# Audio tower on eight cores: expert weights split in pieces, head reordered, one-hots of the second pair of rows made on ScalarE

## The chip, the cores and the metric

One Trainium2 chip, all eight cores, each with four of the 32 batch rows. The metric is device microseconds of the slowest core. The median of the three runs shown before the change is 110.07 us.

## The reference, cut to what matters

```
x: (32, 375, 64)
h = top half (187) of the 375 tokens by score, in order of score, times sigmoid(score)
h = h + attention(layernorm(h))      # 8 heads of width 8, cosine logits * scale + a bias by log-distance
                                     # from a small MLP, softmax, projection
h = h + ffn(layernorm(h))            # layernorm, router, top 2 of 8 experts,
                                     # gelu(xn @ W1[e] + b1[e]) @ W2[e] + b2[e], weighted sum
```

The top half is not taken by a sort. The rank of each token is the number of tokens with a higher score; a one-hot matrix (token by rank) with the gate as its nonzero value, multiplied by the tokens, both orders and gates them.

## The kernel before, in words

Every engine has its own program, written out by hand; semaphores join them, and nothing reorders an engine's work. A wait at the head of an engine therefore holds all that stands behind it. No planner sets the order; the lists of calls at the end of each engine's block do.

**Selection.** A row's 375 tokens lie on 125 partitions in 3 columns. VectorE (DVE) counts the ranks of a column in one instruction (`rank_column`, L743) and makes its one-hot (`place_column`, L750: `place == rank`, times `gate`). TensorE (PE) multiplies the one-hots by the tokens (`gather`, L1213), and ScalarE (ACT) copies the selected tokens out of PSUM (`gathered_tokens`, L425). This is done row by row: rows 0 and 1 are the first pair, rows 2 and 3 the second.

**Attention.** For each row the normalised tokens give queries, keys and values (L1236). ACT squares them (L463), DVE and ACT work out the lengths (`len_step`, `len_roots`), DVE scales (`scale_heads`, L834), and ACT and DVE (GpSimd, POOL, for rows 1 to 3) split the result in a high and a low fp16 part in `stack` (L479, L486, L844, L351). PE turns the heads (`transpose_heads`, L1255); ACT and DVE copy them out (`queries_turned` L492, `keys_turned` L500, `transposed_keys` L857). Then come eight steps of `row_max` on PE (L1275 adds the bias, L1277 the product), each reduced by `split_max` on DVE (L864). After four of them PE turns the queries with their maxima (`queries_less_max`, L1285), ACT copies them (L505), and eight steps of `logits` (L1301 the bias, L1305 the product) follow, each read by `exps` on ACT (L512). `weigh` (L1321), `outputs_back` (L1330), `divide`, `normed_outputs` (L1337), `project` (L1344) and `add_attention` end a row. PE's program interleaves the `row_max` steps of row b+1 with the `logits` of row b. `row_max` n waits for `split_max` n-2, and `queries_less_max` for four or eight of them.

**keep_awake** (L1404) are PE multiplications whose results are not used. They stand between the steps of the head and in front of the first `logits`.

**Experts.** W1 is used as the sum of two fp16 parts. ACT makes the high parts of W1, of the router's weight and of b2 (`high_weights`, L565 to L567) behind `exps(2, 4)`; DVE makes the low parts (`low_weights`, L996 and L997, over all eight experts in one instruction) and the rows of b2 (`bias_rows`, L1003 and L1005) between `split_max(3, 1)` and `split_max(3, 2)`. One semaphore, `experts_ready`, counts all of it to 4, and PE waits for 4 just before `route(0)`.

The order of the head on DVE and PE around the change:

```
DVE: gates_open(2, 2); rank_column(3, 0); place_column(2, 0..2); len_step(0, 0); len_step(0, 1)
     rank_column(3, 1); rank_column(3, 2); newton steps; scale_heads(0); place_column(3, 0)
     low_parts(0); place_column(3, 1); place_column(3, 2); scale_heads(1); moments(2)
     transposed_keys(0, 0..1); moments(3); ln_step(1, 0); split_max(0, 0); ...
PE:  queries_keys_values(1); keep_awake(4); gather(2); keep_awake(46); gather(3); keep_awake(2)
     transpose_heads(0); keep_awake(12); row_max(0, 0); keep_awake(4); row_max(0, 1); ...
```

Of the kernel before, what the change touches and what calls it, by code (L numbers as in the profile page):

```python
# [17 lines left out]
E, HID = 8, 128  # L18
# [58 lines left out]
def passed(eng, sem, value):  # L77

    if value > 0:
        eng.wait_ge(sem, value)  # L80
# [8 lines left out]
def audio_tower(nc, x, small, weights, row_params, experts, w1_twice, w2_rows, b2_twice, rel_log, out):  # L89
# [7 lines left out]
    with ctx:  # L97
        def sb(name, shape, dt=f32):
            return ctx.enter_context(nc.sbuf_tensor(name, shape, dt))
# [4 lines left out]
        def sem(name):  # L104
# [40 lines left out]
        rank = sb("rank", [TP, B, TC])  # L145
        onehot = sb("onehot", [TP, B, TC, LQ])

        stats = sb("stats", [HALF, 2 * B, 6])
# [92 lines left out]
            gelu_done y_ready y_read y_sum y_out h_copied y_last out_done half_ready half_weighed  # L241
            c_small c_weights c_rows m2b_scaled t1_act kT_zero low0_done sooner_done spare""".split()
        S = {n: sem(n) for n in names}
# [9 lines left out]
         half_ready, half_weighed, c_small, c_weights, c_rows, m2b_scaled, t1_act, kT_zero, low0_done,  # L253
         sooner_done, spare) = [S[n] for n in names]
        gates = (gates0, gates1, gates2)
# [124 lines left out]
        def _(act):  # L380
# [72 lines left out]
            def normed_tokens(g):  # L453
# [4 lines left out]
                                     ACT.Copy).then_inc(xnT_out, 1)  # L458

            def squares(b):  # L460
                act.wait_ge(qkv_ready, b + 1)
                pv = qkv_at[b][0:HALF, 0:6 * C].rearrange("p (t f) -> p t f", t=2)
                nc.scalar.activation(sq[:, b, :, :], pv[:, :, 0:2 * C], ACT.Square).then_inc(sq_done, 1)  # L463
# [98 lines left out]
            def high_weights():  # L562

                act.wait_ge(c_moe, 16 * 3)
                nc.scalar.activation(w1s[:, :, 0, :], w1raw[:, :, :], ACT.Copy, scale=WSCALE)  # L565
                nc.scalar.activation(wrs[:, 0, :], wr_raw, ACT.Copy, scale=WSCALE)
                nc.scalar.activation(b2hi[:, :], b2raw[:, :], ACT.Copy).then_inc(experts_ready, 1)  # L567

# [13 lines left out]
            gate_exps(2, 2)  # L582
            normed_tokens(0)
            squares(0)
            squares(1)
            queries_keys_values(0)
            queries_keys_values(1)
            len_roots(0)
            gathered_tokens(2)
            high_parts(0)  # L590
            repeated_parts(0)
            gathered_tokens(3)
            queries_turned(0)
            keys_turned(0)
            ln_roots(1)
            high_parts(1)
            repeated_parts(1)

            queries_less_max(0, 0)
# [3 lines left out]
            exps(0, 1)  # L603
            normed_tokens(1)
            exps(0, 2)
            queries_less_max(0, 1)
            exps(0, 3)
            exps(0, 4)
# [10 lines left out]
            exps(1, 0)  # L619
            exps(1, 1)  # L620
            high_parts(2)
            repeated_parts(2)
            exps(1, 2)
            attention_out(0)
            queries_less_max(1, 1)
            exps(1, 3)
            queries_turned(2)
            keys_turned(2)
            exps(1, 4)
# [16 lines left out]
            exps(2, 4)  # L646
            high_weights()
            normed_out(1)
# [37 lines left out]
        def _(dve):  # L686
# [305 lines left out]

            def low_weights():

                dve.wait_ge(experts_ready, 1)
                nc.vector.scalar_tensor_tensor(w1s[:, :, 1, :], w1raw[:, :, :], WSCALE, w1s[:, :, 0, :], ALU.mult, ALU.subtract)  # L996
                nc.vector.scalar_tensor_tensor(wrs[:, 1, :], wr_raw, WSCALE, wrs[:, 0, :], ALU.mult,  # L997
                                               ALU.subtract).then_inc(experts_ready, 1)

            def bias_rows():  # L1000

                dve.wait_ge(experts_ready, 2)
                nc.vector.tensor_scalar(b2raw[:, :], b2raw[:, :], ident[0:2, 1:2], None, ALU.mult).then_inc(experts_ready, 1)  # L1003
                dve.wait_ge(experts_ready, 3)
                nc.vector.scalar_tensor_tensor(b2rows[0:2, :], b2hi[:, :], part_sign[:, :], b2raw[:, :], ALU.mult,  # L1005
                                               ALU.add).then_inc(experts_ready, 1)

# [41 lines left out]
            rank_column(2, 2)  # L1049
            gates_open(2, 2)  # L1050
            rank_column(3, 0)
            for c in range(TC):
                place_column(2, c)
            len_step(0, 0)
            len_step(0, 1)
            rank_column(3, 1)
            rank_column(3, 2)
            for n in range(2, 2 + NEWTON):
                len_step(0, n)
            scale_heads(0)  # L1060
            place_column(3, 0)
            low_parts(0)
            place_column(3, 1)
            place_column(3, 2)
            scale_heads(1)
            moments(2)
            for hh in range(2):
                transposed_keys(0, hh)
            moments(3)
            ln_step(1, 0)  # L1070

            split_max(0, 0)
            split_max(0, 1)
            for n in range(1, 1 + NEWTON):
                ln_step(1, n)
            split_max(0, 2)
            split_max(0, 3)
            normalise(1)
            split_max(0, 4)
            split_max(0, 5)  # L1080
# [5 lines left out]
            split_max(1, 0)  # L1086
            split_max(1, 1)
            split_max(1, 2)
            len_step(1, 0)
            len_step(1, 1)  # L1090
# [22 lines left out]
            split_max(2, 6)  # L1113
            split_max(2, 7)

            split_max(3, 0)
            divide(1)
            split_max(3, 1)
            low_weights()
            bias_rows()  # L1120
            split_max(3, 2)
# [65 lines left out]
        def _(pe):  # L1187
# [12 lines left out]
            def gather(b):  # L1200
# [7 lines left out]
                for half in range(2):  # L1208
                    at = half * C
                    for c in range(TC):  # L1210
                        if half == 0:
                            pe.wait_ge(onehot_done, TC * b + c + 1)
                        last = mm(gather_at[b][0:HALF, at:at + C], onehot[:, b, c, half * HALF:(half + 1) * HALF],  # L1213
                                  X[:, b, c, :], start=c == 0, stop=c == TC - 1)
# [441 lines left out]
```

## Time and profile before

| | |
|---|---|
| median of three runs | 110.07 us |
| the profiled execution: its own time | 109.89 us |
| its span (core 6, the slowest) | 108.2 us |
| spans of the eight cores | 106.2 to 108.2 us |
| busy on core 6: PE, DVE, ACT, POOL | 94.0, 77.5, 58.9, 20.9 us |
| chain that ended last: PE, DVE, ACT | 60%, 23%, 7% |

PE is the engine that is busy longest and the one that the chain runs through most; about 2.07 us at the start and a part of the rest of its busy time are `keep_awake`. Its own rate depends on the granted clock: 1.00 in the windows below is 2.4 GHz, 0.50 is 1.2 GHz. All times are in us from the start of the span of core 6 unless another core is named.

### The profile page before, as it was taken

What the parts mean: (1) busy time and instruction counts of PE and PEld (TensorE: products, weight loads), DVE (VectorE), ACT (ScalarE), POOL (GpSimd) and SP (SyncE); (2) the same over time, 40 slices, a digit from 0 to 9 for tenths busy, and PEclk for the clock granted to TensorE, in tenths of its full rate; (3) what the DMA queues carried; (4) which work ended last, traced back from release to release, by engine and by line L of the source; (5) the groups of instructions that cost most, each with busy time, mean ns of one, the idle gap of its engine ahead of it and who ended that gap; (6) DMA issues with size and microseconds to landing.
All of it is one profiled execution on the core that took longest, in us unless ns stands there. A gap on an engine that the chain in (4) does not pass through costs nothing.

```text
span 108.2 us, 2549 instructions; the slowest of 8 cores (106.2 to 108.2 us)
## 1 busy us (share of the span) xinstructions
PE 94.0 (87%) x913; PEld 70.5 (65%) x913; DVE 77.5 (72%) x265; ACT 58.9 (54%) x157; POOL 20.9 (19%) x57
## 2 busy tenths in 40 slices
PE   1999998997989999968999943999798999999960
PEld 1765896996778766545855822645575688798750
DVE  5769969998898537654472567547776789999382
ACT  3982712543826766575876571125569765647130
POOL 7560300010040000030400000000000006678810
PEclk9999999999999999999999996569999999999996
DMA  2610340694000000000000000000000000000000
GB/s 45 108 51 2 88 85 0 169 279 174 0 3 0 0 6 0 0 3 0 0 6 0 0 0 0 6 0 0 0 0 6 0 3 0 9 15 16 17 13 14
DMA packets 4514, 3.02 MB, mean 28 GB/s; under 512 B 1251, under 2 KB 4243, under 8 KB 4501
## 3 DMA queue, kind: packets, MB, share of 16 engines
q1 hardware_dynamic: 4351, 2.81, 10.4%
q10 hardware_dynamic: 150, 0.04, 0.5%
q8 instruction: 7, 0.11, 0.5%
q14 instruction: 6, 0.05, 0.2%
HBM read 2.65 MB, written 0.21 MB: 26 GB/s over the span
## 4 chain that ended last, share of the span: by engine, by line
PE 60%; DVE 23%; ACT 7%; issue 5%; POOL 2%; ACTq 0%; POOLq 0%; DVEq 0%
PE s L1301 8%; PE s L1404 7%; PE s L1393 6%; PE s L1275 5%; PE s L1305 4%; PE s L1277 4%; DVE stack L864 4%; PE MB L1321 3%; PE s L1370 2%; PE s L1421 2%; PE s L1236 2%; PE s L1196 2%; DVE yw L981 2%; DVE n_z L911 2%; PE s L1285 1%
## 5 line engine op out<-in xcount | busy, mean ns | idle before, releaser
L864 DVE TENSOR_REDUCE stack<-s 94x2 f16<-94x374 f32 x32 | 17.0, 546 | 13.0 <-PE s L1277 12.8
L512 ACT ACTIVATE P<-s 94x376 f32<-94x376 f32 (+1 forms) x32 | 15.2, 478 | 15.9 <-PE s L1305 12.6
L1301 PE MATMUL s<-bias_k,flip 96*94 96x376 f16 (+1 forms) x64 | 16.7, 344 | 0.0
L372 POOL TENSOR_TENSOR yw<-yw 94x256 f32<-94x256 f32 (+2 forms) x18 | 9.1, 505 | 38.9 <-DVE yw L981 37.9
L1404 PE MATMUL s<-ident 128*128 128x128 f16 (+1 forms) x178 | 14.2, 236 | 2.3 <-POOL ident L318 2.3
L1404 PEld LDWEIGHTS s<-ident 128*128 128x128 f16 (+1 forms) x178 | 12.5, 109 | 3.5 <-POOL ident L318 2.3
L559 ACT ACTIVATE hT<-s,experts_p 128x188 f32<-128x188 f32 x32 | 11.2, 421 | 3.5 <-PE s L1370 3.4
L1275 PE MATMUL s<-bias_q,flip 96*94 96x374 f16 x32 | 11.3, 352 | 1.3 <-ACT qT L492 0.6
L1277 PE MATMUL s<-kT,qT 128*94 128x374 f16 x32 | 10.9, 341 | 0.0
L1305 PE MATMUL s<-qT,kT 128*94 128x188 f16 (+1 forms) x64 | 10.9, 252 | 0.0
L1305 PEld LDWEIGHTS s<-qT,kT 128*94 128x94 f16 (+1 forms) x64 | 8.3, 129 | 2.9
L1393 PE MATMUL s<-w,hT 128*94 128x64 f32 x96 | 10.0, 249 | 0.0
L1393 PEld LDWEIGHTS s<-w,hT 128*94 128x94 f32 x96 | 8.8, 162 | 1.4 <-issue 1.1
L1301 PEld LDWEIGHTS s<-bias_k,flip 96*94 96x94 f16 (+1 forms) x64 | 7.1, 132 | 2.5 <-issue 0.6
L1321 PE MATMUL MB<-P,V 93*32 93x188 f32 (+1 forms) x128 | 8.3, 345 | 0.0
L1370 PE MATMUL s<-xsT,w1s 128*128 128x188 f16 x64 | 7.8, 245 | 0.3 <-ACT hT L559 0.3
L351 POOL TENSOR_TENSOR stack<-qn,stack 94x128 f16<-94x128 f32 x6 | 2.4, 424 | 27.4 <-ACT stack L479 27.4
L1275 PEld LDWEIGHTS s<-bias_q,flip 96*94 96x94 f16 x32 | 4.1, 127 | 4.3 <-issue 1.6
L1370 PEld LDWEIGHTS s<-xsT,w1s 128*128 128x128 f16 x64 | 5.1, 101 | 1.4 <-ACT hT L559 0.7
L743 DVE SCALAR_TENSOR_TENSOR flags<-s,sc,before 125x375 f16<-125x375 f32 x9 | 5.2, 605 | 0.4 <-PE s L1196 0.3
L505 ACT ACTIVATE qT<-s 128x188 f16<-128x188 f16 x8 | 2.6, 322 | 5.1 <-PE s L1285 5.0
L1285 PE MATMUL s<-ident,stack 94*128 94x94 f16 x16 | 2.1, 222 | 3.3 <-DVE stack L864 3.2
(189 smaller groups left out, 173.0 us busy)
## 6 DMA issues: line engine op xcount, KB each, us to landing
bias_k<-bias_scratch SPq DMA_DIRECT2D x2, 423.0 KB, 6.7
w1raw<-w_twice_dram SPq DMA_DIRECT2D x1, 512.0 KB
bias_q<-bias_scratch SPq DMA_DIRECT2D x1, 421.5 KB, 4.8
X<-in_x_dram SPq DMA_DIRECT2D x4, 90.0 KB, 3.6
w<-w_rows_dram SPq DMA_DIRECT2D x1, 256.0 KB, 6.2
out_dram<-yo SPq DMA_DIRECT2D x4, 23.5 KB
out_dram<-yo SPq DMA_DIRECT2D x4, 23.2 KB
w_all<-weights_dram SPq DMA_DIRECT2D x1, 65.0 KB
```

Of the source, the lines that this page charges most:

```text
L372: nc.gpsimd.tensor_tensor(yw[:, m, 0:half, :], yw[:, m, 0:half, :], yw[:, m, half:2 * half, :], ALU.add).then_inc(y_sum, 1)
L512: nc.scalar.activation(P[0:rows, pair, 2 * k:2 * k + 2, :].rearrange("p j l -> p (j l)"), s2[0:rows, 512 * k:512 * k + 2 * LQ], ACT.Exp, s ...
L559: nc.scalar.activation(hT[:, e, 2 * b:2 * b + 2, :].rearrange("p t l -> p (t l)"), layer1[n % 4][:, 0:LQ], ACT.Gelu, bias=b1c[:, e:e + 1], ...
L864: nc.vector.tensor_reduce(stack[:, b, half, 0, 2 * j:2 * j + 2, 24:25], s1[0:HALF, 512 * (n % 2):512 * (n % 2) + 2 * NSEL].rearrange("p (h ...
L1275: mm(o.rearrange("p (h m) -> p h m", h=2), flip16[:, :], bias_q[:, 2 * j:2 * j + 2, shear:shear + NSEL], start=True, stop=False)
L1277: mm(o.rearrange("p (h m) -> p h m", h=2), qT1[:, b, g, half * HALF:(half + 1) * HALF], kT[:, b, g, hh:hh + 2, 0:NSEL], start=False, stop= ...
L1301: mm(s2[0:rows, at:at + 2 * LQ].rearrange("p (h l) -> p h l", h=2), flip16[:, 0:rows], bias_k[:, part, h0:h0 + 2, shear:shear + LQ], start ...
L1305: last = mm(s2[0:rows, at + j * LQ:at + (j + 1) * LQ], kT[:, b, g, 2 * k + j, tile * HALF:tile * HALF + rows], qT2[:, g, :], start=False, ...
L1321: last = mm(MB[QW * hh:QW * hh + QW, g * LQ:(g + 1) * LQ], V[0:rows, b, tile, 4 * g + hh, :], P[0:rows, u, hh, :], start=tile == 0, stop=t ...
L1370: last = mm(layer1[n % 4][:, 0:LQ], w1s[:, e, part, :], xsT[:, 2 * b:2 * b + 2, :].rearrange("p t l -> p (t l)"), start=part == 0, stop=pa ...
L1393: last = mm(o[:, (e - at) * C:(e - at + 1) * C], hT[:, e, m, :], w2[:, e, :], start=False, stop=True, skip_group_check=True)
L1404: mm(bank[:, 0:128], operand[:, :], operand[:, :], start=True, stop=True)
```

## The change

1. The one-hots of rows 2 and 3 are made on ACT: `away = |rank - place|` (Abs), then `onehot = relu(gate - gate * away)`. DVE makes `gate_neg = -gate` for both rows in one small instruction. DVE makes the one-hots of rows 0 and 1 as before.
2. The head is reordered. On DVE the ranks of row 3 move ahead, and `moments(3)` and `ln_step(1, 0)` move behind `split_max(0, 3)`. On PE `gather(3)` moves behind `row_max(0, 0)`; `transpose_tokens(1)` moves behind `queries_less_max(0, 1)`. On ACT `len_roots(0)` moves ahead of the copies of the queries, and some copies change places.
3. `high_weights` (without b2) moves from behind `exps(2, 4)` to the head, behind `ln_roots(1)` and ahead of `queries_less_max(0, 0)`. b2's high part becomes `high_biases`, behind `exps(1, 3)`. `low_weights` is cut in two halves of four experts each, behind `split_max(1, 1)` and `split_max(1, 2)`. `bias_rows` moves behind `split_max(2, 7)`.
4. On ACT, `repeated_parts(2)` and `high_parts(2)` move ahead of `exps(1, 1)`, and `queries_turned(2)` and `keys_turned(2)` ahead of `exps(1, 3)`.

```diff
+            def away_from_rank(b, c):
+                act.wait_ge(rank_done, TC * b + c + 1)
+                passed(act, placed, TC * (b - 2))
+                nc.scalar.activation(away[:, c, :], place[:, :], ACT.Abs, scale=-1.0,
+                                     bias=rank[:, b, c:c + 1]).then_inc(away_done, 1)
+            def place_column(b, c):
+                act.wait_ge(away_done, TC * (b - 2) + c + 1)
+                act.wait_ge(gate_done, 7)
+                nc.scalar.activation(onehot[:, b, c, :], away[:, c, :], ACT.Relu, scale=gate_neg[:, b - 2, c:c + 1],
+                                     bias=gate[:, b, c:c + 1]).then_inc(placed, 1)
...
@@ ACT
             normed_tokens(0)
+            for c in range(TC):
+                away_from_rank(2, c)
             squares(0)
+            place_column(2, 0)
             squares(1)
+            place_column(2, 1)
+            place_column(2, 2)
+            len_roots(0)
             queries_keys_values(0)
+            away_from_rank(3, 0)
+            away_from_rank(3, 1)
             queries_keys_values(1)
-            len_roots(0)
+            high_parts(0)
             gathered_tokens(2)
-            high_parts(0)
             repeated_parts(0)
-            gathered_tokens(3)
+            away_from_rank(3, 2)
+            for c in range(TC):
+                place_column(3, c)
             queries_turned(0)
             keys_turned(0)
-            ln_roots(1)
+            gathered_tokens(3)
             high_parts(1)
             repeated_parts(1)
+            ln_roots(1)
+            high_weights()
 
             queries_less_max(0, 0)
...
             exps(0, 1)
-            normed_tokens(1)
             exps(0, 2)
             queries_less_max(0, 1)
+            normed_tokens(1)
             exps(0, 3)
...
             exps(1, 0)
-            exps(1, 1)
             high_parts(2)
             repeated_parts(2)
+            exps(1, 1)
             exps(1, 2)
             attention_out(0)
+            queries_turned(2)
             queries_less_max(1, 1)
+            keys_turned(2)
             exps(1, 3)
-            queries_turned(2)
-            keys_turned(2)
+            high_biases()
             exps(1, 4)
...
             exps(2, 4)
-            high_weights()
             normed_out(1)
@@ DVE
+            def low_weights(half):
+                if half == 0:
+                    dve.wait_ge(experts_ready, 1)
+                    nc.vector.scalar_tensor_tensor(wrs[:, 1, :], wr_raw, WSCALE, wrs[:, 0, :], ALU.mult, ALU.subtract)
+                e = slice(half * E // 2, (half + 1) * E // 2)
+                nc.vector.scalar_tensor_tensor(w1s[:, e, 1, :], w1raw[:, e, :], WSCALE, w1s[:, e, 0, :], ALU.mult,
+                                               ALU.subtract).then_inc(low_done, 1)
...
             gates_open(2, 2)
+            dve.wait_ge(gate_done, 6)
+            nc.vector.tensor_scalar(gate_neg[:, :, :], gate[:, 2:4, :], -1.0, None, ALU.mult).then_inc(gate_done, 1)
             rank_column(3, 0)
-            for c in range(TC):
-                place_column(2, c)
+            rank_column(3, 1)
             len_step(0, 0)
             len_step(0, 1)
-            rank_column(3, 1)
             rank_column(3, 2)
             for n in range(2, 2 + NEWTON):
                 len_step(0, n)
             scale_heads(0)
-            place_column(3, 0)
+            scale_heads(1)
             low_parts(0)
-            place_column(3, 1)
-            place_column(3, 2)
-            scale_heads(1)
             moments(2)
             for hh in range(2):
                 transposed_keys(0, hh)
+            split_max(0, 0)
+            split_max(0, 1)
+            split_max(0, 2)
+            split_max(0, 3)
             moments(3)
             ln_step(1, 0)
-            split_max(0, 0)
-            split_max(0, 1)
+            split_max(0, 4)
             for n in range(1, 1 + NEWTON):
                 ln_step(1, n)
-            split_max(0, 2)
-            split_max(0, 3)
             normalise(1)
-            split_max(0, 4)
             split_max(0, 5)
...
             split_max(1, 1)
+            low_weights(0)
             split_max(1, 2)
+            low_weights(1)
             len_step(1, 0)
...
             split_max(2, 7)
+            bias_rows()
 
             split_max(3, 0)
             divide(1)
             split_max(3, 1)
-            low_weights()
-            bias_rows()
             split_max(3, 2)
@@ PE
             gather(2)
-            keep_awake(46)
-            gather(3)
-            keep_awake(2)
+            keep_awake(44)
             transpose_heads(0)
             keep_awake(12)
...
             row_max(0, 0)
+            gather(3)
+            row_max(0, 1)
             keep_awake(4)
-            row_max(0, 1)
-            keep_awake(6)
             row_max(0, 2)
...
             logits(0, 0)
             row_max(0, 6)
-            transpose_tokens(1)
             logits(0, 1)
             row_max(0, 7)
             logits(0, 2)
             queries_less_max(0, 1)
+            transpose_tokens(1)
             logits(0, 3)
...
-            pe.wait_ge(experts_ready, 4)
+            pe.wait_ge(experts_ready, 1)
+            pe.wait_ge(low_done, 2)
+            pe.wait_ge(b2_masked, 2)
```

## Rows read from the trace of the kernel before

**Rows 1.** Page, span in 40 slices: PE's granted clock in tenths

```profile
PEclk9999999999999999999999996569999999999996
```

**Rows 2.** Stretches, core 6: length, busy us of PE, PEld, DVE, ACT, POOL; clock; DMA

```profile
33.00:46.00 13.00, 12.78 (x114) 9.00 (x111) 8.22 (x21) 8.75 (x24) 0.22 (x1) 1.00 0.00 1
...
68.00:70.00 2.00, 2.00 (x9) 1.25 (x7) 1.22 (x4) 0.48 (x1) 0.00 (x0) 0.50 0.04 8
```

**Rows 3.** Timeline of PE, 53 to 73: start, us, engine, line, tiles, [idle before, releaser]

```profile
53.10 0.25 PE L1285 MATMUL s<-ident,stack 94*128 94x94 f16 x2
...
56.78 0.33 PE L1275 MATMUL s<-bias_q,flip 96*94 96x374 f16 x1
...
62.49 0.33 PE L1305 MATMUL s<-qT,kT 128*93 128x188 f16 x2
...
66.76 0.34 PE L1285 MATMUL s<-ident,stack 94*128 94x94 f16 x2 [2.79 <-DVE stack L864]
...
72.99 0.36 PE L1275 MATMUL s<-bias_q,flip 96*94 96x374 f16 x1
```

**Rows 4.** Timeline of DVE, 63 to 66

```profile
63.20 1.23 DVE L996 SCALAR_TENSOR_TENSOR w1s<-w1raw,w1s 128x1024 f16<-128x1024 f32 x1 [1.58 <-ACT b2hi L567]
...
65.05 0.74 DVE L1005 SCALAR_TENSOR_TENSOR b2rows<-b2hi,part_sign,b2raw 2x512 f16<-2x512 f16 x1
```

**Rows 5.** Timeline of ACT at 61

```profile
61.51 1.04 ACT L565 ACTIVATE w1s<-w1raw 128x1024 f16<-128x1024 f32 x1
```

**Rows 6.** Spans and mean granted clock of the cores

```profile
core 0: 106.5 us, clock 0.971
```

**Rows 7.** Timeline of DVE, 38 to 60: waits for PE's row_max and ACT's squares

```profile
38.54 0.55 DVE L864 TENSOR_REDUCE stack<-s 94x2 f16<-94x374 f32 x1 [0.78 <-PE s L1277]
40.09 0.68 DVE L816 TENSOR_REDUCE len_v<-sq 94x64 f32<-94x512 f32 x1 [1.00 <-ACT sq L463]
...
59.83 0.55 DVE L864 TENSOR_REDUCE stack<-s 94x2 f16<-94x374 f32 x1 [1.98 <-PE s L1277]
```

**Rows 8.** Timeline of PE in the head, 20 to 33

```profile
20.96 1.16 PE L1213 MATMUL MA<-X,onehot 125*94 125x64 f32 x12
21.96 2.73 PE L1404 MATMUL s<-ident 128*128 128x128 f16 x46
...
26.87 0.33 PE L1255 MATMUL s<-ident,stack 94*128 94x94 f16 x4
...
28.27 0.33 PE L1275 MATMUL s<-bias_q,flip 96*94 96x374 f16 x1 [0.23 <-DVE kT L857]
...
30.38 0.32 PE L1275 MATMUL s<-bias_q,flip 96*94 96x374 f16 x1
...
32.91 0.48 PE L1301 MATMUL s<-bias_k,flip 96*94 96x376 f16 x2
```

**Rows 9.** Timeline of ACT in the head, 20 to 33

```profile
20.94 0.38 ACT L463 ACTIVATE sq<-s 94x256 f32<-94x256 f32 x1 [0.27 <-PE s L1236]
...
28.92 0.30 ACT L432 ACTIVATE ln_y<-mv,eps 94x4 f32<-94x4 f32 x1
...
32.13 0.33 ACT L505 ACTIVATE qT<-s 128x188 f16<-128x188 f16 x1 [1.97 <-PE s L1285]
```

**Rows 10.** Timeline of DVE in the head, 20 to 29

```profile
20.19 0.95 DVE L750 TENSOR_SCALAR onehot<-place,rank,gate 125x188 f32<-125x188 f32 x3
...
24.92 0.49 DVE L844 TENSOR_TENSOR stack<-qn,stack 94x128 f16<-94x128 f32 x2 [0.19 <-ACT stack L479]
...
28.16 0.35 DVE L757 BATCH_NORM_STATS2 stats<-hsel 94x6 f32<-94x64 f32 x2
```

**Rows 11.** Timeline of PE, 46 to 50, at the start of row 2

```profile
46.64 0.34 PE L1255 MATMUL s<-ident,stack 94*128 94x94 f16 x4 [0.43 <-POOL stack L351]
...
49.72 0.36 PE L1275 MATMUL s<-bias_q,flip 96*94 96x374 f16 x1 [0.48 <-ACT kT L500]
```

**Rows 12.** Timeline of ACT: the second of its two table loads

```profile
81.06 1.28 ACT L667 ACT_TABLE_LOAD   x1
```

More of the change, by code:

```diff
@@ L146, in audio_tower @@
         onehot = sb("onehot", [TP, B, TC, LQ])
+        away = sb("away", [TP, TC, LQ])
+        gate_neg = sb("gate_neg", [TP, 2, TC])
         stats = sb("stats", [HALF, 2 * B, 6])
@@ L241, in audio_tower @@
             gelu_done y_ready y_read y_sum y_out h_copied y_last out_done half_ready half_weighed
-            c_small c_weights c_rows m2b_scaled t1_act kT_zero low0_done sooner_done spare""".split()
+            c_small c_weights c_rows m2b_scaled t1_act kT_zero low0_done sooner_done low_done
+            b2_done b2_masked placed away_done spare""".split()
         S = {n: sem(n) for n in names}
@@ L253, in audio_tower @@
          half_ready, half_weighed, c_small, c_weights, c_rows, m2b_scaled, t1_act, kT_zero, low0_done,
-         sooner_done, spare) = [S[n] for n in names]
+         sooner_done, low_done, b2_done, b2_masked, placed, away_done, spare) = [S[n] for n in names]
         gates = (gates0, gates1, gates2)
@@ L565, in high_weights, with high_biases @@
                 nc.scalar.activation(w1s[:, :, 0, :], w1raw[:, :, :], ACT.Copy, scale=WSCALE)
-                nc.scalar.activation(wrs[:, 0, :], wr_raw, ACT.Copy, scale=WSCALE)
-                nc.scalar.activation(b2hi[:, :], b2raw[:, :], ACT.Copy).then_inc(experts_ready, 1)
+                nc.scalar.activation(wrs[:, 0, :], wr_raw, ACT.Copy, scale=WSCALE).then_inc(experts_ready, 1)
+            def high_biases():
+                nc.scalar.activation(b2hi[:, :], b2raw[:, :], ACT.Copy).then_inc(b2_done, 1)
             empty_values()
@@ L991, in total @@
                                         yw[:, m, :, :].rearrange("p e d -> p d e"), AX.X, ALU.add).then_inc(y_last, 1)
[L993 to L998, printed above, removed]
+            def low_weights(half):
[5 more added lines that the diff above has]
+                                               ALU.subtract).then_inc(low_done, 1)
             def bias_rows():
-                dve.wait_ge(experts_ready, 2)
-                nc.vector.tensor_scalar(b2raw[:, :], b2raw[:, :], ident[0:2, 1:2], None, ALU.mult).then_inc(experts_ready, 1)
-                dve.wait_ge(experts_ready, 3)
+                dve.wait_ge(b2_done, 1)
+                nc.vector.tensor_scalar(b2raw[:, :], b2raw[:, :], ident[0:2, 1:2], None, ALU.mult).then_inc(b2_masked, 1)
+                dve.wait_ge(b2_masked, 1)
                 nc.vector.scalar_tensor_tensor(b2rows[0:2, :], b2hi[:, :], part_sign[:, :], b2raw[:, :], ALU.mult,
-                                               ALU.add).then_inc(experts_ready, 1)
+                                               ALU.add).then_inc(b2_masked, 1)
             def attention_out(b):
@@ L1211, in gather @@
                         if half == 0:
-                            pe.wait_ge(onehot_done, TC * b + c + 1)
+                            pe.wait_ge(placed, TC * (b - 2) + c + 1) if b >= 2 else pe.wait_ge(onehot_done, TC * b + c + 1)
                         last = mm(gather_at[b][0:HALF, at:at + C], onehot[:, b, c, half * HALF:(half + 1) * HALF],
```

## The prediction, made before the result was known

> **What bounds the kernel now.** I began with the page's 40 slices. PE's granted clock is full everywhere but in one dip past the middle, slices of 6, 5, 6 and 9 tenths [rows 1]. So there is one place where PE does its work at the low level, and the question is what stands in front of it. Next I cut the span in stretches. From 33 to 46 PE is busy 12.78 of 13.00 us at clock 1.00; from 68 to 70 it is busy all the time at clock 0.50, which is 1.2 GHz [rows 2]. PE is the bound on both, but in the second it does half.
>
> The timeline of PE shows the cause. The logits of row 2 end at 62.49 + 0.33 = 62.82. The next turn of queries, `queries_less_max(3, 0)`, starts at 66.76, after 2.79 us of pure idleness put down to DVE's `split_max`; between the two lies only `project(1)`, itself late [rows 3]. On DVE there is `low_weights`, 1.23 us from 63.20, which had waited 1.58 us for ACT's b2hi, and then `bias_rows`, whose last instruction starts at 65.05 and takes 0.74 [rows 4]. On ACT the copy of W1 takes 1.04 us from 61.51 [rows 5]. So the weight split, which only the experts read, holds two `split_max`, and these hold PE. After that gap the clock is low: PE was idle for most of 4 us before it fell, and it is back at full by 73.
>
> **The stall at 62.8 goes (-3.79 us).** With nothing ahead of `split_max(3, 2)` and `(3, 3)`, the maxima of the last `row_max`, which PE does ahead of the logits at 62.49, are ready about as PE ends these. PE then does `project(1)` and turns the queries. Two products of one row of the timeline overlap, so PE's order is free at an estimated 62.66, half of 0.33 before the end; four small products of the projection take an estimated 0.31, and the turn starts at 62.97 where it started at 66.76 [rows 3]: 3.79 us. The bounds are 3.94, from the end at 62.82 without a projection, and 2.79, the wait alone. Next in line to be late is `exps(2, 5)`, whose logits are long there, so nothing takes its place.
>
> **The low clock goes (-2.55 us on core 6).** From `queries_less_max(3, 0)` at 66.76 to `row_max(3, 7)` at 72.99 are 6.23 us. The same sequence of PE's list for the row before, `queries_less_max(2, 0)` to `row_max(2, 7)`, runs at full clock from 53.10 to 56.78, 3.68 us [rows 3]. The difference is 2.55. Core 0, with the same program, ended at 106.5 against 108.2 [rows 6]; the other cores lose less to the clock, down to an estimated 1.5. The slowest core gains most, as it was slowest for this.
>
> **Where the weight work goes.** The first half of `low_weights` (half of 1.23, plus the small router part: an estimated 0.8 us) falls in front of the `split_max` at 38.54, before which DVE idled 0.78; the second (0.65) in front of the squares' sum at 40.09, before which it idled 1.00 [rows 7]. Both are hidden, the first just so. `bias_rows` (about 1.2 us: 0.74 and a shorter one before it, [rows 4]) falls in front of the `split_max` at 59.83, with 1.98 idle [rows 7]. Without that cover each would hold a `split_max`, and PE, for its length: at most 0.8 + 0.65 + 1.2 = 2.65. I take 0. b2's high part on ACT, behind `exps(1, 3)`, is under the 1.04 of W1 [rows 5] and lies where I find no waiting reader, 0.
>
> **The one-hots on ACT.** None of the twelve exists in the trace. The nearest row on ACT is a copy of 128 x 188 in 0.33 us [rows 9]; from below 0.30, that of four elements, from above 0.38, that of 256 [rows 9]. I take 0.33, some 0.22 of ACT's order when they stand back to back. DVE is rid of six at 0.95/3 each [rows 10], 1.9 us, and gets one small instruction (an estimated 0.16). ACT idled before the squares [rows 9], so the three Abs of row 2 fit before `squares(0)`. `squares(1)` starts at 20.94 as before [rows 9]; two one-hots follow it, so the last of row 2 is ready at about 21.75. `gather(2)` (six products in 1.0 us of PE's order, 20.96 to 21.96 [rows 8]) then has four left: it ends at 22.45, half a microsecond later than before. 44 `keep_awake` at 2.73/46 take 2.61, so PE can turn the heads of row 0 at 25.07. DVE's own chain gets there at the same time: its low parts began at 24.92 [rows 10], with 0.49 for the second of them, and come an estimated 0.35 sooner, as one rank count instead of two is left between the lengths and the Newton steps: they end at 25.1. I take 25.1 for the turn that was at 26.87 [rows 8]: 1.75 us won here.
>
> **But the head gives it back on ACT (net 0).** From the turn to `row_max(0, 0)` it was 28.27 - 26.87 = 1.40 [rows 8]; ACT now has four small instructions to finish first, so 1.5: 26.6. From `row_max(0, 0)` to `(0, 3)` it was 30.38 - 28.27 = 2.11 [rows 8]. Now `gather(3)` stands between (1.0) and six `keep_awake` fewer (0.33), 2.78: `row_max(0, 3)` at 29.4. Its maxima are on `stack` 1.0 us later, at 30.4. Only then does DVE start `moments(3)`, whose 0.76 are read from its start at 28.16 to the ACT roots that it released at 28.92; the two root instructions take an estimated 0.5 (0.30 for the first, [rows 9, 10]). ACT stands in that wait, with `high_weights` behind it (1.04 [rows 5] and a small one, an estimated 0.1), and `queries_less_max(0, 0)` behind that: 30.4 + 0.65 to 0.76 + 0.5 + 1.05 = 32.6. Before, that copy was at 32.13 [rows 9], and the first `logits` at 32.91 [rows 8]. Now they start at 32.6 + 0.33 = 32.95. The 1.7 us end as a hole in PE before `logits(0, 0)`. Behind it PE is full [rows 2], so this offset stays: +0.04. With W1's copy out of that place it would have been -1.0; the other bound is the copy delayed by another 1.0 should the ACT instructions be at their upper price.
>
> **Row 2's start (-0.9 us).** PE waited 0.43 for POOL's low parts before it turned row 2's heads, and at 49.72 it had waited 0.48 for ACT's last key copy [rows 11]. The copies for the low parts now go ahead of `exps(1, 1)`, so the 0.43 goes. `keys_turned(2)` goes ahead of `exps(1, 3)`, which takes another 0.48 off that copy: the `row_max` at 49.72 starts at about 48.8, -0.9. `exps(1, 3)` is then a microsecond later, but `logits(1, 5)`, which needs it, is behind five other PE steps. Between 0 and -1.4 I take -0.92.
>
> **The sum.** 109.89 - 3.79 - 2.55 + 0.04 - 0.92 = 102.67, say 102.7 us. It is made against the profiled execution's own 109.89 (span 108.2); that is 0.18 under the median of 110.07, so read against the median it would be 102.9. The next slowest core comes out just under: 106.5 - 3.8 - 1.6 - 0.9 = 100.2 of span for core 0 against 101.0.
>
> **The rivals.**
> *Abs needs another table.* Then ACT switches before the Abs of row 2, back before Ln, again for row 3 and back: 4 x 1.28 = 5.1 us [rows 12], nearly all in the head: 102.7 + 3.5 to 5.1, about 107. For it: no Abs in the trace. Against: Gelu is the first function after the start that loads one; Relu, Square, Ln, Exp and Copy share what was there. Chance 0.02.
> The Trainium skill, "ScalarE: Activation LUTs", section "Table sets: the hidden batching unit", puts abs among the cheap functions that stand in every set; by that rule the Abs costs no load and this rival's time is 102.7, where bare rows would leave it a chance of 0.1.
> *The head pays.* If ACT is not held, the 1.0 us of the W1 copy or more is won: 101.4. For it: my chain has many links; against: each is in program order. 0.10.
> *The covers are thin.* The half splits and the later `exps(1, 3)` hold PE and row 2's start wins nothing: 102.7 + 0.9 + 0.5 to 1.2, about 104.3. For it: 0.78 of idleness for 0.8 of work [rows 7]. 0.12.
> *Another dip.* PE now has holes in the head (about 0.5 us after the turn of the heads, about 1 before `logits(0, 0)`). If the clock falls once there, it costs what it cost here, 1.5 to 2.55: 104.7. Against: the waits of [rows 11] left the clock full. 0.08.
> *Slower than before.* The same fall, but the clock stays low through the stretch from 33 to 46, where PE has no slack [rows 2]. It decides from the point where more than 7.2 us of full-rate work is done at half: with all 12.8 of that stretch the end is 102.7 + 12.8 = 115.5. Against: the dip seen ends by itself within about 7 us under dense work [rows 1, 3]. 0.03.
> My forecast, all four terms within about a microsecond together, 0.65.
>
> **The numbers.** Range 101.2 to 104.9: down to a head that pays, up to thin covers or one more dip; it leaves out the table loads, the stuck clock and the ends of the others. A measurement of this kernel tells about 2% from no change: under 107.9 is faster, over 112.3 slower. All cases but the last two lie under 107.9, and the table loads mostly do: faster 0.95, same 0.02, slower 0.03.
>
> **What would show it.** The page's clock row has no dip before the end. `queries_less_max(3, 0)` has no wait for DVE of over 0.3 us. `logits(0, 0)` starts near 32.9, with PE idle about 1 us before it while ACT copies W1. The DVE one-hots are 6, not 12, and ACT's Abs and Relu take about 0.33 us each. The `row_max(2, 1)` starts near 48.8. The prediction is wrong if the dip is elsewhere, if a `split_max` waits for weights in row 1, or if `logits(0, 0)` is off by more than half a microsecond.

## The result and the profile after

The change made the kernel faster: ratio 0.943 to the kernel before, 95% interval 0.938 to 0.949. The profiled execution took 103.98 us (span 102.2) against 109.89. Of the four executions timed, two (106.8 us) had one or two cores held back by some 3 us, which lifts the median of all four to 105.37, outside the forecast range of 101.2 to 104.9, so the ratios and all figures below are of the undisturbed ones, here 103.65 and 103.98, which lie inside it. The point, 102.7, was 1.3 us too low for the profiled one.

The page of the changed kernel, its slowest core (core 5): the header, and PE's granted clock in 40 slices.

```profile
span 102.2 us, 2541 instructions; the slowest of 8 cores (100.8 to 102.2 us)
PE 91.6 (90%) x903; PEld 70.0 (69%) x903; DVE 75.2 (74%) x261; ACT 63.4 (62%) x169; POOL 21.2 (21%) x57
PEclk9999999975999999999999999999999999999996
```

The dip past the middle [rows 1] is gone, and there is a new one, in the head. PE's busy time fell from 94.0 to 91.6 us, as less of its work is done at the low clock; ACT's rose by 4.5.

The timeline of PE where the stall was. L1373 is the projection, L1314 the turn of the queries, L1304 the bias part of `row_max`.

```profile
62.88 0.33 PE L1334 MATMUL s<-qT,kT 128*93 128x188 f16 x2
63.04 0.47 PE L1373 MATMUL MB<-w_all,onT 65*94 65x64 f32 x4
63.36 0.26 PE L1314 MATMUL s<-ident,stack 94*128 94x94 f16 x2
...
67.01 0.36 PE L1304 MATMUL s<-bias_q,flip 96*94 96x374 f16 x1
```

No wait stands between these rows. In [rows 3] 4.27 us lie between the start of the last logits row and the turn of the queries; here 0.48 do: -3.79 us. From the turn to `row_max(3, 7)` are 3.65 us where there were 6.23: -2.58. Both are the sizes forecast.

The weight work on DVE, from its timeline on the same core: the small router part, the first half, `split_max(1, 2)`, the second half; then the rows of b2 and `split_max(3, 0)`.

```profile
38.99 0.15 DVE L1027 SCALAR_TENSOR_TENSOR wrs<-experts_p,wrs 128x8 f16<-128x8 f32 x1
39.06 0.68 DVE L1029 SCALAR_TENSOR_TENSOR w1s<-w1raw,w1s 128x512 f16<-128x512 f32 x1
39.85 0.55 DVE L894 TENSOR_REDUCE stack<-s 94x2 f16<-94x374 f32 x1
40.32 0.68 DVE L1029 SCALAR_TENSOR_TENSOR w1s<-w1raw,w1s 128x512 f16<-128x512 f32 x1
...
58.66 0.74 DVE L1037 SCALAR_TENSOR_TENSOR b2rows<-b2hi,part_sign,b2raw 2x512 f16<-2x512 f16 x1
60.22 0.55 DVE L894 TENSOR_REDUCE stack<-s 94x2 f16<-94x374 f32 x1 [0.82 <-PE s L1306]
```

All of it lies in what was idleness [rows 7], and PE does not wait for it: 0.82 us of the 1.98 before `split_max(3, 0)` are even left.

Row 2's start, from PE's timeline: the heads are turned without a wait; the key copies of ACT are still waited for at the second `row_max`.

```profile
47.36 0.33 PE L1284 MATMUL s<-ident,stack 94*128 94x94 f16 x4
...
50.11 0.36 PE L1304 MATMUL s<-bias_q,flip 96*94 96x374 f16 x1 [0.62 <-ACT kT L516]
```

**The head** is where the sum missed. To compare cores, each stage is measured from the core's own first product of queries, keys and values, since the cores reach it between 18.3 and 19.6 us. PE of the kernel before, core 6, at that product and at the same product of row 2:

```profile
19.36 1.54 PE L1236 MATMUL s<-w_all,xnT 65*94 65x192 f32 x8
...
37.37 0.81 PE L1236 MATMUL MA<-w_all,xnT 65*94 65x192 f32 x4
```

PE of the changed kernel on core 3, whose clock stays full:

```profile
18.56 1.54 PE L1265 MATMUL s<-w_all,xnT 65*94 65x192 f32 x8
...
22.20 2.62 PE L1433 MATMUL s<-ident 128*128 128x128 f16 x44
24.66 0.33 PE L1284 MATMUL s<-ident,stack 94*128 94x94 f16 x4
...
26.67 0.33 PE L1304 MATMUL s<-bias_q,flip 96*94 96x374 f16 x1 [0.85 <-ACT qT L508]
...
29.18 0.32 PE L1304 MATMUL s<-bias_q,flip 96*94 96x374 f16 x1
...
32.73 0.52 PE L1330 MATMUL s<-bias_k,flip 96*94 96x376 f16 x2 [1.18 <-ACT qT L521]
...
37.54 0.81 PE L1265 MATMUL MA<-w_all,xnT 65*94 65x192 f32 x4
```

| from the first product to | before | after, core 3 | difference | forecast |
|---|---|---|---|---|
| turn of row 0's heads | 7.51 | 6.10 | -1.41 | -1.75 |
| `row_max(0, 0)` | 8.91 | 8.11 | -0.80 | -1.67 |
| `row_max(0, 3)` | 11.02 | 10.62 | -0.40 | -0.98 |
| `logits(0, 0)` | 13.55 | 14.17 | +0.62 | +0.04 |
| product of row 2 | 18.01 | 18.98 | +0.97 | +0.04 |

The shape is as forecast: the head is ahead until `row_max(0, 3)`, and PE then stands 1.18 us before `logits(0, 0)` for the copy of the queries on ACT, behind W1's copy. But each step is later than forecast, by 0.93 us in all.

Core 5, the slowest, has the dip besides. Its stretch from 24 to 25 us, and its `keep_awake` row, which took 2.62 on core 3:

```profile
24.00:25.00 1.00, 1.00 (x12) 1.00 (x11) 0.98 (x7) 1.00 (x5) 0.00 (x0) 0.50 0.80 309
```

```profile
22.68 3.86 PE L1433 MATMUL s<-ident 128*128 128x128 f16 x44
```

The granted clock is 0.50, which is 1.2 GHz, in each of the three microseconds from 22 to 25, and partly so in the one before and the one behind (0.93 and 0.87). Row 2's product comes 20.03 us after the first one, 1.05 later than on core 3. Before the clock fell, PE had waited in `gather(2)` for ACT's one-hots (busy 0.76 and 0.80 of the microseconds from 20 to 22). The other seven cores wait in the same way, and their clock stays full.

### The profile page after: what moved, and what is told of

The parts are those of the page before. It is cut to its first block, busy times and chain, and to the rows that moved or that the text cites. A ratio compares the mean times of both kernels' runs of the same rounds, so it can differ in the third digit from the quotient of the medians.

```text
span 102.2 us, 2541 instructions; the slowest of 8 cores (100.8 to 102.2 us)
## 1 busy us (share of the span) xinstructions
PE 91.6 (90%) x903; PEld 70.0 (69%) x903; DVE 75.2 (74%) x261; ACT 63.4 (62%) x169; POOL 21.2 (21%) x57
## 4 chain that ended last, share of the span: by engine, by line
PE 60%; DVE 21%; ACT 8%; issue 7%; POOL 1%; POOLq 0%; ACTq 0%; DVEq 0%
PE s L1433 9%; PE s L1330 8%; PE s L1422 6%; PE s L1304 5%; PE s L1306 4%; PE s L1334 4%; PE MB L1350 4%; PE s L1399 2%; DVE stack L894 2%; DVE flags L773 2%; DVE yw L1011 2%; DVE n_z L941 2%; PE MB L1422 1%; ACT onehot L473 1%; DVE n_x L945 1%
## 5 line engine op out<-in xcount | busy, mean ns | idle before, releaser
L1330 PE MATMUL s<-bias_k,flip 96*94 96x376 f16 (+1 forms) x64 | 15.7, 325 | 1.2 <-ACT qT L521 1.2
L1433 PEld LDWEIGHTS s<-ident 128*128 128x128 f16 (+1 forms) x168 | 13.1, 118 | 3.3 <-POOL ident L321 2.3
L1304 PE MATMUL s<-bias_q,flip 96*94 96x374 f16 x32 | 10.6, 331 | 0.9 <-ACT kT L516 0.6
L1334 PE MATMUL s<-qT,kT 128*94 128x188 f16 (+1 forms) x64 | 10.4, 243 | 0.0
L1306 PE MATMUL s<-kT,qT 128*94 128x374 f16 x32 | 10.3, 323 | 0.0
L1334 PEld LDWEIGHTS s<-qT,kT 128*94 128x94 f16 (+1 forms) x64 | 7.8, 122 | 2.4
L1304 PEld LDWEIGHTS s<-bias_q,flip 96*94 96x94 f16 x32 | 3.9, 121 | 3.1 <-ACT kT L516 1.0
L1011 DVE TENSOR_TENSOR yw<-s,wfull 94x512 f32<-94x512 f32 (+1 forms) x6 | 3.8, 638 | 1.4 <-PE s L1422 1.4
L1350 PEld LDWEIGHTS MB<-P,V 93*32 93x32 f32 (+1 forms) x128 | 2.7, 108 | 2.6 <-issue 1.0
```

The costliest lines, as they stand in the source:

```text
L1304: mm(o.rearrange("p (h m) -> p h m", h=2), flip16[:, :], bias_q[:, 2 * j:2 * j + 2, shear:shear + NSEL], start=True, stop=False)
L1306: mm(o.rearrange("p (h m) -> p h m", h=2), qT1[:, b, g, half * HALF:(half + 1) * HALF], kT[:, b, g, hh:hh + 2, 0:NSEL], start=False, stop= ...
L1330: mm(s2[0:rows, at:at + 2 * LQ].rearrange("p (h l) -> p h l", h=2), flip16[:, 0:rows], bias_k[:, part, h0:h0 + 2, shear:shear + LQ], start ...
L1334: last = mm(s2[0:rows, at + j * LQ:at + (j + 1) * LQ], kT[:, b, g, 2 * k + j, tile * HALF:tile * HALF + rows], qT2[:, g, :], start=False, ...
L1350: last = mm(MB[QW * hh:QW * hh + QW, g * LQ:(g + 1) * LQ], V[0:rows, b, tile, 4 * g + hh, :], P[0:rows, u, hh, :], start=tile == 0, stop=t ...
L1433: mm(bank[:, 0:128], operand[:, :], operand[:, :], start=True, stop=True)
```

## The experiments

All are timed against the kernel before, which took 110.16 us beside runs 1, 2, 4 to 6, 8 and 9, and 110.30 beside 3, 7, 10 and 11, where the intervals are wider. The ratio and its 95% interval stand with each; "head" is the time from the first product of queries, keys and values to that of row 2, in the cores whose clock stayed full (18.01 before, 18.98 to 19.04 in the change).

**1. The weights alone.** The old head, with

```
 ACT:  repeated_parts(1)
+      high_weights()          # without b2
       queries_less_max(0, 0)
DVE:   split_max(1, 1); +low_weights(0); split_max(1, 2); +low_weights(1)
DVE:   split_max(2, 7); +bias_rows()
ACT:   exps(1, 3); queries_turned(2); keys_turned(2); +high_biases()
```

> The kernel before with the weight split alone moved: high_weights behind repeated_parts(1) in the head, low_weights in halves behind split_max(1, 1) and (1, 2), bias_rows behind split_max(2, 7), b2's high part behind exps(1, 3) and the copies. Head, one-hots and the copies of row 2 as before. Theory (the stall of 3.79 us and the low clock behind it, 2.55 us, are all that the weights cost, and ACT has 1.97 us of idleness for W1 in the old head): 109.9 - 6.3 = 103.6 us, first logits at the same distance from the first queries-keys-values product as before (13.55 us), clock full on all cores until PE ends. Rival (the gain needs the new head to make room for W1 on ACT): logits(0, 0) 1 us later, 104.6 us or more.

Measured: 103.69 us, ratio 0.941 (0.939 to 0.943); head 18.01. W1's copy costs the old head nothing, as ACT's timeline shows:

```profile
30.28 1.04 ACT L565 ACTIVATE w1s<-w1raw 128x1024 f16<-128x1024 f32 x1
31.23 0.19 ACT L566 ACTIVATE wrs<-experts_p 128x8 f16<-128x8 f32 x1
32.34 0.33 ACT L505 ACTIVATE qT<-s 128x188 f16<-128x188 f16 x1 [0.92 <-PE s L1292]
```

It is done 0.92 us before PE has the queries ready. This one part gives the time of the whole change.

**2. The weights and row 2's start.**

```
-exps(1, 1)
 high_parts(2); repeated_parts(2)
+exps(1, 1)
 exps(1, 2); attention_out(0)
+queries_turned(2)
 queries_less_max(1, 1)
+keys_turned(2)
 exps(1, 3)
-queries_turned(2); keys_turned(2)
```

> As the run with the weights alone, and the two reorderings on ACT at row 2 (high and repeated parts ahead of exps(1, 1), queries_turned(2) and keys_turned(2) ahead of exps(1, 3)). One-hots on DVE and the old head. Theory (the copies of row 2 are worth 0.9 us, and the new head with its one-hots on ACT loses 0.6 us where the clock stays full and 1.6 where it falls): 102.7 us, faster than the whole change (103.8) by about 1 us. Rival (the new head is worth what it costs): the same as the whole change.

Measured: 102.89 us, ratio 0.934 (0.933 to 0.935); head 18.01. 0.8 us for row 2, against 0.9. It is faster than the whole change by 1.0 us (0.934 against 0.943, intervals apart): the head and the one-hots take back what row 2 gives.

**3. The clock's share of the stall.** The kernel before, with unused work in the gap:

```
 project(1)
+pe.wait_ge(t1_out, 2 * B); pe.wait_ge(t1_act, 2 * B)
+keep_awake(46, bank=MA)
 queries_less_max(3, 0)
```

> The kernel before with 46 unused products put into PE's gap between project(1) and queries_less_max(3, 0); the wait for DVE is left as it is. Theory (the gap costs twice, 3.79 us of waiting and 1.5 to 2.55 us of low clock behind it): the wait stays, queries_less_max(3, 0) to row_max(3, 7) goes from 6.23 to about 3.7 us, no core shows a lower clock before PE's end, and the time is 107.6 us. Rival (the low clock has another cause than the gap, or costs nothing since DVE bounds that stretch): 110 us.

Measured: 107.37 us, ratio 0.978 (0.973 to 0.983). PE's timeline on core 1, its slowest:

```profile
63.67 2.73 PE L1404 MATMUL MA<-ident 128*128 128x128 f16 x46
66.62 0.26 PE L1285 MATMUL s<-ident,stack 94*128 94x94 f16 x2 [0.22 <-DVE stack L864]
...
70.27 0.36 PE L1275 MATMUL s<-bias_q,flip 96*94 96x374 f16 x1
```

And PE's clock on its page:

```profile
PEclk9999999999999999999999999999999999999995
```

The wait for DVE ends where it did, but the stretch behind it takes 3.65 us instead of 6.23, and the dip is gone. So the stall cost twice, and some 2.5 us of it was clock. The two prices of the forecast are shown apart.

**4. W1's copy out of the chain.**

```
-ln_roots(1); high_weights()
+high_weights(); ln_roots(1)
```

> The changed kernel with one swap on ACT: high_weights ahead of ln_roots(1), in the 1.73 us in which ACT waits for moments(3). Theory (W1's copy stands in the chain from row_max(0, 3) by moments(3) and the roots to logits(0, 0)): PE's wait of 1.18 us before logits(0, 0) goes down to about 0.15, -1.0 us: 102.8 us. Rival (the queries less maxima are late for another reason, or the gain is lost behind logits(0, 0) to DVE): within 0.3 us of the change.

Measured: 103.93 us, ratio 0.944 (0.942 to 0.945); head 18.98 to 19.00 (19.16 on one core). The theory fell: nothing is won. The wait before `logits(0, 0)` is gone, and PE of core 6 waits for DVE's maxima instead:

```profile
33.54 0.36 PE L1304 MATMUL s<-bias_q,flip 96*94 96x374 f16 x1 [0.35 <-DVE stack L894]
...
35.20 0.26 PE L1314 MATMUL s<-ident,stack 94*128 94x94 f16 x2 [0.66 <-DVE stack L894]
```

DVE's timeline on the same core says why: its normalising and the two key copies of row 1 stand ahead of `split_max(0, 6)`.

```profile
32.04 0.98 DVE L837 TENSOR_SCALAR xn<-hsel,mv,ln_y 94x64 f32<-94x64 f32 x4
32.94 0.54 DVE L894 TENSOR_REDUCE stack<-s 94x2 f16<-94x374 f32 x1
33.40 0.71 DVE L887 COPY kT<-MA 32x376 f16<-32x376 f16 x2
34.14 1.00 DVE L894 TENSOR_REDUCE stack<-s 94x2 f16<-94x374 f32 x2
```

**5. DVE's maxima first, alone.** The changed kernel with

```
 split_max(0, 4)
+split_max(0, 5)
 ln_step(1, 1..3); normalise(1)
-split_max(0, 5); transposed_keys(1, 0..1)
 split_max(0, 6); split_max(0, 7)
+transposed_keys(1, 0..1)
```

> The changed kernel with DVE's split_max(0, 5) to (0, 7) ahead of the Newton steps and row 1's key copies, but W1's copy still ahead of queries_less_max(0, 0) on ACT. Theory (two chains of the same length stand between row_max(0, 3) and row 2: W1's copy on ACT, and DVE's normalising and key copies; either alone holds PE): first queries-keys-values product to that of row 2 stays at 18.8 to 19.0 us and the time within 0.3 us of the change, where both together gave 18.2 us. Rival (DVE's order is what held it, W1's copy nothing): 18.2 us and 0.7 us faster.

Measured: 103.75 us, ratio 0.942 (0.940 to 0.945); head 18.98 to 19.03. Nothing either, with W1 still in its place.

**6. The swap of 4 with keep_awake moved** (this is the base of the next run): `keep_awake(14); gather(2); keep_awake(38)` in place of 4 and 44, that is 52 products in place of 48 (the expectation has "4 fewer", which is a slip).

> As the swap, and 10 of the keep_awake products that stood behind gather(2) now stand ahead of it (14 and 38 instead of 4 and 44; 4 fewer in all), where PE waits for the one-hots from ACT. Theory (the clock fell on core 5 because PE waited in gather(2) for ACT's one-hots): no core shows a granted clock under 1.00 between 18 and 30 us, and the slowest core gains up to 1 us on runs in which one had the dip: about 102.3. Rival (the dip is chance and not tied to these waits): some core still shows it, 102.8.

Measured: 103.67 us, ratio 0.941 (0.939 to 0.943); head 19.0, no core with a dip in the profile. The gain that was expected, to 102.3, did not come although the dips were absent; 7 and 8 take this up.

**7. Both chains at once.** Run 6 with DVE's order of run 5.

> The run with swap and keep_awake, and on DVE split_max(0, 5) ahead of the three Newton steps and split_max(0, 6) and (0, 7) ahead of the copies of row 1's keys. Theory (with W1 out of ACT's way, PE waits for split_max behind DVE's normalising and key copies, 0.35 and 0.65 us): both waits go, 102.9 us against 103.7. Rival (the work on DVE is only moved, and row_max(1, 0) waits for the keys in its place): 103.6.

Measured: 103.07 us, ratio 0.938 (0.935 to 0.942); head 18.19 to 18.21. The interval overlaps that of run 6; what is clear is the head. Each alone gave 19.0, together 18.2, which is still 0.2 behind the head before the change. Two chains of one length stand between `row_max(0, 3)` and row 2, W1's copy on ACT and the normalising on DVE, and either holds PE alone. Both begin with `moments(3)`, which stands behind `split_max(0, 3)` since `gather(3)` went behind `row_max(0, 0)`; that this order is the reason is read from the lists and was not tried by itself. (`keep_awake` had no part in it: run 6 had it too, with a head of 19.0.)

**8. keep_awake moved, alone.** The changed kernel with 14 and 38 for 4 and 44.

> The changed kernel with 10 keep_awake products moved from behind gather(2) to ahead of it (14 and 38 for 4 and 44), nothing else. Theory (PE's waits for ACT's one-hots in gather(2) are what the clock falls for): no core under a granted clock of 1.00 between 18 and 30 us, median 0 to 0.8 us under the change as it is. Rival: dips remain, same time.

Measured: 103.77 us, ratio 0.942 (0.940 to 0.944); no dip on any of the eight cores. The edit fills PE's waits in `gather(2)`. The stretch from 20 to 22 us, on core 5 of the changed kernel and on core 6 of this run:

```profile
20.00:22.00 2.00, 1.57 (x14) 1.12 (x12) 1.59 (x5) 1.83 (x6) 0.00 (x0) 0.96 0.83 189
```

```profile
20.00:22.00 2.00, 1.94 (x25) 1.67 (x23) 1.59 (x5) 1.83 (x6) 0.00 (x0) 1.00 0.91 206
```

Against run 9, the same kernel with 4 and 44, the time is not clear of the noise.

**9. The changed kernel again,** on the chip of 5 and 8.

> The changed kernel itself, for a comparison on one chip with the next two. Theory: 103.8 us, and the slowest core is one whose clock fell near 22 us, or one that started its first queries-keys-values product late. Rival (the dip near 22 us was a single case): no core with a dip, slowest span about 101.5.

Measured: 103.91 us, ratio 0.944 (0.941 to 0.946), and no dip on any core of this profile either. The slowest cores were these, against core 3:

```profile
core 3: 100.9 us, clock 1.000
...
core 6: 102.1 us, clock 0.991
core 7: 102.2 us, clock 0.990
```

Their first product came at 19.62 and 19.63 us, against 18.38 on core 3; the difference in span is the same 1.2 us. So the rival was right that the dip can be absent, and wrong on the slowest span, which it put at 101.5: without a dip the slowest core is one that starts late, as the theory had it.

**What the runs together say of this dip.** The profiles with 4 and 44 products (the change, 4, 5 and 9) show it on three cores of 32, and these are the three whose first product came between 18.59 and 18.65 us; cores that reached it at 18.57 and 18.66 kept the clock. Run 9 had no core in that stretch, so its lack of dips says little. With 14 and 38 (6, 7 and 8) three cores reached it at 18.59, 18.61 and 18.65, and none fell. The spans and clocks of the other executions agree: the three cores with the dip have a mean granted clock of 0.974 over the span, and a core with 0.974 or 0.975 stands in 7 of the 14 executions with 4 and 44, the profiled ones among them, and in none of the 15 with 14 and 38. That moving `keep_awake` prevents the dip is therefore likely, though on few cases. Where the dip comes, it does set the time, if by little: in each of those 7 executions a core with it is the slowest or level with the slowest, 0 to 0.5 us above the next core without it.

**10. The one-hots back on DVE,** in the new order: `place_column(2, ...)` behind `rank_column(3, 0)`, `place_column(3, ...)` behind `low_parts(0)`.

> The changed kernel with the one-hots of rows 2 and 3 back on DVE (three behind rank_column(3, 0), three behind low_parts(0)), all else in the new order. Theory (the head is late because DVE works off maxima, moments, normalising and key copies of one another behind row_max(0, 3), not because of the one-hots' price on ACT): first queries-keys-values product to that of row 2 takes 19.0 to 19.4 us as with them on ACT (18.0 before the change), and with no dip of the clock in the head the time is 103.6 to 104.0 us. Rival (ACT's 0.45 us a piece instead of 0.33 is what costs): 18.3 us and 102.9.

Measured: 105.57 us, ratio 0.961 (0.954 to 0.969). Where the clock stays full the head is 19.2, no shorter than with the one-hots on ACT. Core 3, one line of DVE and two of PE:

```profile
24.67 0.94 DVE L770 TENSOR_SCALAR onehot<-place,rank,gate 125x188 f32<-125x188 f32 x3
```

```profile
27.01 0.33 PE L1296 MATMUL s<-bias_q,flip 96*94 96x374 f16 x1 [0.96 <-DVE kT L877]
...
33.07 0.52 PE L1322 MATMUL s<-bias_k,flip 96*94 96x376 f16 x2 [1.18 <-ACT qT L521]
```

From `row_max(0, 3)` to row 2 the head is as in the change, 8.40 us against 8.36, with the same 1.18 us before `logits(0, 0)`. That part of the theory holds. But the run does not show that ACT's price for a one-hot is free: DVE now makes those of row 3 ahead of row 0's key copies, and PE waits 0.96 us for these before `row_max(0, 0)`, in the place where it waited 0.85 for ACT. One hold stands in place of the other.

On three of the eight cores the clock falls at 28 us, and there the head is 20.8. Core 4, stretches of 2 us: PE is busy half the time in two of them, then the clock is at half:

```profile
24.00:26.00 2.00, 1.03 (x21) 0.88 (x19) 1.82 (x7) 0.98 (x4) 0.00 (x0) 1.00 0.63 246
26.00:28.00 2.00, 1.04 (x19) 0.86 (x16) 1.61 (x8) 1.44 (x3) 0.00 (x0) 1.00 0.00 0
28.00:30.00 2.00, 2.00 (x15) 2.00 (x14) 0.55 (x1) 0.00 (x0) 0.00 (x0) 0.56 0.04 8
```

The expected 103.6 to 104.0 is missed by this dip of 1.6 us. The three cores are the three latest starters (first product at 19.35 to 19.49 us, the other five at 18.29 to 18.76), so it comes on top of their late start. Core 3 was busy as little, 1.11 and 1.04 us in the same two stretches, and kept its clock.

**11. The one-hots of row 3 alone on ACT, in the old head.** Run 2, with ACT's part of row 3 in its idleness:

```
 squares(0)
+away(3, 0)
 squares(1); ...; gathered_tokens(2)
+away(3, 1); place(3, 0); place(3, 1); away(3, 2)
 high_parts(0)
+place(3, 2)
 repeated_parts(0)
DVE: rank_column(3, 0); +gate_neg; ...; scale_heads(0); -place(3, 0); low_parts(0); -place(3, 1..2)
```

> The run with weights and row 2 on the old head (102.89 us), with the one-hots of row 3 alone made on ACT, in its idle 1.45 us behind gathered_tokens(2), and those of row 2 left on DVE; PE's order as before. Theory (in the old head gather(3), and with it the turn of row 0's heads, waits for DVE's three one-hots of row 3, 0.18 and 0.53 us and the DVE time of three): row_max(0, 0) comes about 0.95 us sooner, 102.0 us. Rival (ACT's high and repeated parts of row 0 get as late as DVE gets early): 102.9.

Measured: 102.18 us, ratio 0.930 (0.925 to 0.935); head 17.36, 0.65 shorter than before the change, not 0.95. Core 5:

```profile
25.36 0.88 PE L1239 MATMUL MB<-X,onehot 125*94 125x64 f32 x8 [0.35 <-ACT onehot L471]
...
27.59 0.33 PE L1301 MATMUL s<-bias_q,flip 96*94 96x374 f16 x1 [0.23 <-DVE kT L881]
```

PE still waits 0.35 us in `gather(3)` for ACT. This kernel beats both, the one before by some 8 us and the changed one (0.943) by some 1.5. Of run 2 (0.934) its interval is not clear; what shows the step there is the head, 17.36 against 18.01 on every core.

## Why the prediction was right, and where it missed

- **The stall goes, -3.79.** Measured -3.79.
- **The clock comes back, -2.55.** Measured -2.58, and run 3 shows its price alone.
- **The weights are hidden, 0.** Right, for all three pieces; run 1 took 103.69 us where 103.6 were expected.
- **Row 2's start, -0.92.** From row 2's product to the `row_max` that waits for ACT's keys were 12.35 us and are 11.43: -0.92. Run 2 gave 0.8.
- **The head, +0.04: missed, +0.97.** Three terms of this step were mis-sized.
  The first is the price of a one-hot on ACT. I took 0.33 us from a plain copy and 0.38 as the upper bound. The changed kernel's rows by tile:

```profile
L467 ACT ACTIVATE away<-place,rank x6: 438/439/446, 18.5 to 24.4; 125x188 f32<-125x188 f32 x6
L473 ACT ACTIVATE onehot<-away,gate,gate_neg x6: 532/537/540, 19.9 to 25.6; 125x188 f32<-125x188 f32 x6
```

  0.44 and 0.54 us (minimum, median, maximum in ns). The copy has constants for scale and bias, Abs takes the bias from memory, Relu both, and from each of these rows to the next it is 0.1 more. The Trainium skill, "ScalarE: Activation LUTs", section "What ACT_TABLE_LOAD costs", gives 186 ns + 0.833 ns an element and about 93 ns for each pointer operand; by that rule an estimated 436 and 529 ns, and the trace agrees (438 to 446 and 532 to 540). ACT still has two table loads in all, so Abs brought none; the Trainium skill, same page, section "Table sets: the hidden batching unit", puts abs in every set, and the trace agrees: the two loads are at 1.76 and 75.09 us, and were at 1.82 and 81.06 before.
  So `gather(2)` ended later and the heads' turn was 0.34 us later than forecast. The second term is the way from the turn to `row_max(0, 0)`, taken as 1.5 and measured as 2.01: the same prices, and ACT's backlog of four of them, for which PE waits 0.85. From there to `row_max(0, 3)` it went 0.27 better than taken (2.51 for 2.78), and on to `logits(0, 0)` as taken, 3.55. The third is the way from `logits(0, 0)` to row 2, taken as unchanged behind a PE without slack; it grew by 0.35, as the four transposes of rows 2 and 3's tokens take 0.53 us of PE's order in their new place instead of 0.32, and 0.14 stand in the steps around them. What makes them slower there was not tried.
- **The step that failed.** The first two terms above, 0.34 and about 0.5 us, are the price of the one-hots on ACT and its backlog, and make up most of the 0.93. They are sizes. The mechanism failed in another place, in "with W1's copy out of that place it would have been -1.0". Run 4 took the copy away and won nothing. Runs 5 and 7 showed why: a second chain, on DVE, of the same length. I had followed only one of two chains that begin with `moments(3)`. Even with both mended the head was 18.2, behind the 18.01 of before.
- **Another dip, 0.08.** It came, in the head, on some cores. Its place was not the holes that I named but `gather(2)` before them. Its price was 1.0 us in the head, less than the 1.5 to 2.55 of the rival.
- **The signs of being wrong.** Two of the three that the prediction named for itself appeared: the dip is elsewhere, and `logits(0, 0)` is off by more than half a microsecond, 14.17 us behind the first product where 32.95 - 19.36 = 13.59 were forecast. Abs and Relu did not take the 0.33 us either.
- **The slowest core.** The prediction says that core 6 was slowest for its clock. That is 1.0 of the 1.7 us between it and core 0; the other 0.7 are its later first product, 19.36 against 18.69 us.
- **The slower side and the table loads** did not come.

With the head's true +0.97 in place of +0.04 the sum is 103.6, against 103.98 measured. The 0.4 left are the dip on that core, 1.0, less its earlier start of 0.7. So the time lies in the range because the two large terms were right; that the two misses of about a microsecond were cut by an earlier start is luck.

What stays open: why the clock falls in `gather(2)` on cores that start between 18.59 and 18.65 us and not on those just beside them, and why in the head of run 10 it fell on the three latest starters alone.

## What to carry to other kernels

- Work for a later stage that stands ahead of the bound engine's releasers costs its wait, and then the clock behind the wait. Look in the trace for an engine's idle stretches and put it there in pieces; here that was nearly the whole gain.
- When a chain is shortened, ask which other chain starts at the same point. An edit that wins nothing can be half of a pair: two runs at 19.0 us gave 18.2 together.
- Moving work to an idle engine pays only where its result is waited for: row 3's one-hots on ACT were worth 0.65 us in the old order; both rows', together with the new order, came out 1.0 us behind the old head.

## What the runs showed that I had not expected

- The eight cores reach the same instruction up to 1.3 us apart (18.3 to 19.6 us), and carry that to the end. A late start often makes the slowest core, so a cost on an early core is free up to its lead. A dip of 1.0 us on cores that started 1.0 us early used that lead up, and made them level with or slower than the latest.
- The clock can fall with no long wait: PE was busy three quarters of the two microseconds before it fell in the changed kernel, and half of the four before it fell in run 10, where no single wait was over 0.97 us. Cores with the same busy share kept it.
